# Four unused products of constants ahead of TensorE's wait for weighted rows, in the attention pass of a graph network

### Which function is being tuned?

```python
e = leaky_relu(a_src[src] + a_dst[dst], negative_slope=0.2)
m = segment_max(e, dst, num_segments=N)
p = exp(e - m[dst])
denom = segment_sum(p, dst, num_segments=N)
alpha = p / (denom[dst] + 1e-16)
out = segment_sum(alpha[:, :, None] * h[src], dst, num_segments=N)
```

### Which lines change?

Ahead of the two waits of each batch of four products, TensorE first waits until the bank of the first product is free (a wait that stood ahead of the product itself, and still does), and then makes four products of 128x128 constants in f32 into that bank. Nothing reads them.

```diff
+        FILL = 4
...
+            def keep_busy(bank):
+                for _ in range(FILL):
+                    nc.tensor.matmul(ps[:, bank, 0:P], g.ident[:, :], g.upto[:, :], start=True, stop=True)
...
                     ch = GB * m - 40 + sl
                     if sl % U == 0:
+                        from_first(pe, added, ch - 3)
+                        keep_busy(sl % U)
                         pe.wait_ge(ohf_ready, SB * m - 10 + sl // U + 1)
                         pe.wait_ge(by_dve, SB * m - 10 + sl // U + 1)
                     pe.wait_ge(by_act, ch + 1)
```

### What does the profiler show before the change?

How to read it: one execution, slowest core, us unless ns; L and a number is a source line. 1 busy time by engine, 2 the same in 40 slices (tenths; PEclk the granted TensorE clock), 3 DMA queues, 4 the chain that set the end, 5 groups by cost and what they waited for, 6 DMA issues and landing times. The chain is left out here.

```text
span 6025.9 us, 70000 instructions
## 1 busy us (share of the span) xinstructions
PE 4239.1 (70%) x18152; PEld 3136.2 (52%) x18152; DVE 2770.9 (46%) x7322; ACT 1979.7 (33%) x5006; POOL 2277.1 (38%) x2356
## 2 busy tenths in 40 slices
PE   4376766667643049972307999999999997629992
PEld 3244444444423038861105777677777885616651
DVE  2488888888886211114305777533332332610104
ACT  1244444444531013320004666433333332211112
POOL 0366666666647767767772000100010000030004
PEclk8656566665665559986758999999999998759996
DMA  2643434343320137752102333533335332121212
GB/s 86 199 123 109 114 109 114 109 114 108 86 64 0 56 113 210 211 172 80 31 0 74 103 99 100 182 101 100 103 113 164 97 98 70 45 85 56 74 45 92
DMA packets 618026, 603.74 MB, mean 100 GB/s; under 512 B 151544, under 2 KB 541081, under 8 KB 617651
## 3 DMA queue, kind: packets, MB, share of 16 engines
q1 hardware_dynamic: 501064, 333.49, 18.6%
q0 software_dynamic: 110320, 259.57, 14.6%
q10 hardware_dynamic: 6268, 6.40, 0.3%
HBM read 428.62 MB, written 171.37 MB: 100 GB/s over the span
## 5 line engine op out<-in xcount | busy, mean ns | idle before, releaser
L1932 PE MATMUL gl_ps<-hp,gl_wide 128*128 128x512 f32 x7203 | 1735.8, 398 | 298.3 <-ACT gl_wide L1991 290.8
L1932 PEld LDWEIGHTS gl_ps<-hp,gl_wide 128*128 128x128 f32 x7203 | 1345.7, 188 | 631.5 <-ACT gl_wide L1991 295.1
L1024 PE MATMUL gs_ps<-gs_rows,gs_ohf 128*128 128x260 f32 x1760 | 871.3, 621 | 400.2 <-DVE gs_rows L1177 354.2
L911 POOL DMA_INDIRECT gs_rows<-gtable,gs_idx x880 | 912.0, 1036 | 578.4 <-PE gs_ps L1024 303.0
L1991 ACT CAST gl_wide<-gl_adj 128x512 fp32r<-128x512 uint8 (+2 forms) x1274 | 757.4, 596 | 1073.6 <-PE gl_ps L1932 709.1
L1292 POOL DMA_INDIRECT adj<-value,place x832 | 853.2, 1025 | 310.9 <-issue 269.4
L1024 PEld LDWEIGHTS gs_ps<-gs_rows,gs_ohf 128*128 128x128 f32 x1760 | 442.5, 292 | 514.8 <-issue 436.8
L1991 DVE CAST gl_wide<-gl_adj 128x512 fp32r<-128x512 uint8 (+2 forms) x637 | 262.1, 412 | 723.1 <-PE gl_ps L1932 667.3
L1894 POOL DMA_DIRECT2D parts<-gl_parts x98 | 56.9, 581 | 1224.8 <-DVE gl_parts L2071 1214.3
L961 ACT ACTIVATE gs_rows<-gs_rows 128x64 f32<-128x64 f32 x1760 | 488.0, 338 | 0.0
L2037 DVE TENSOR_TENSOR gl_cs<-gl_cs,gl_adj 128x512 f32<-128x512 f32 (+2 forms) x624 | 411.6, 660 | 60.8 <-DMA gl_adj<-adj 5.0
(11 more groups left out here) (379 smaller groups left out, 5215.9 us busy)
## 6 DMA issues: line engine op xcount, KB each, us to landing
gl_adj<-adj SPq DMA_DIRECT2D x1617, 64.0 KB, 1.9
m_w<-in_L_ffn_W SPq DMA_DIRECT2D x114, 512.0 KB, 5.1
adj<-gs_zero SPq DMA_DIRECT2D x49, 784.0 KB, 4.5
parts<-gl_parts POOLq DMA_DIRECT2D x98, 384.0 KB, 3.0
hp<-parts POOLq DMA_DIRECT2D x14, 1792.0 KB, 9.6
gl_own<-parts POOLq DMA_DIRECT2D x147, 128.0 KB, 3.5
n_w<-in_L_ffn_w SPq DMA_DIRECT2D x16, 1024.0 KB, 11.9
slots<-gs_zero SPq DMA_DIRECT2D x3, 4864.0 KB, 19.3
```

What stands on the lines that cost most here:

```text
L911: pool.indirect_dma_start(rows[:, z, k, :], None, g.gtable, bass.IndirectOffsetOnAxis(idx[:, z, k:k + 1], 0)).then_inc(landed[z], 16)
L1024: nc.tensor.matmul(ps[:, sl % U, 0:D + HEADS], ohf[:, (sl // U) % 2, sl % U, :], slot_row(z, sl)[:, 0:D + HEADS], start=True, stop=True).t ...
L1932: ins = nc.tensor.matmul(ps[:, bank(n, u), :], wide[:, (NT * n + j) % WR, u * P:(u + 1) * P], hp[:, j, :], start=j == 0, stop=j == NT - 1)
```

### How fast was the old version?

| What | Before |
|---|---|
| time, median of 3 | 6029.81 us (6025.09 to 6033.91) |
| the profiled execution: time, span | 6027.5 us, 6025.9 us |
| first and last start of the products of L1024 | 277.0 us, 1740.4 us |
| stretch 900 to 1050 us: TensorE busy, granted clock | 104.23 us, 0.65 |
| the same stretch: VectorE, ScalarE, GpSimd busy | 121.20, 73.07, 91.38 us |
| L1024, matmul instructions (two for one f32 product) | 1760, 871.3 us busy |
| L1177 before L1024: idle time of TensorE | 354.2 us, 194 times |

### What happened to the run time?

The kernel needs nearly the same time, 0.14% more.

The changed kernel takes 6039.0 us (median of 40 runs) against 6029.4 us before (40 runs), a ratio of 1.0014 with a 95% interval of 1.0010 to 1.0019: 9.6 us slower, small but outside the noise.

What follows compares the result with a forecast made beforehand. VectorE was taken to pace the attention pass. Up to 29 us saved on its waits for products, a few us more on transposes, less 5 to 10 us of overrun, gave about 25 us less: 6004 us, range 5955 to 6065 us.

Steps and rivals of the forecast that it cites:

- VectorE paces the pass and TensorE matters through its latency alone: Attention pass: VectorE busy 121.20 of 150 us, more than any other engine; TensorE waits for it nearly every batch, 297.0 us.
- The clock would rise to 0.8 or more, as the engine idles less: TensorE's granted clock in the attention pass, about 0.6 before, was to rise, ending products about 0.5 us sooner.
- Four products would take 2.0 us at the lower and 1.2 us at the upper level: Estimated time of each added batch, set by weight loads: 4 x 0.50 us or 4 x 0.30 us, against 1.8 us waits.
- Half of a 47.9 us wait of the sums for a product, 29 us over the pass, would be saved: VectorE's sums wait for TensorE's products 47.9 us in 1200 us, 58 us over the pass; up to half was to go.
- A few us more from the transposes that VectorE waits for: Extra saving of a few us, from TensorE's transposes reaching the waiting VectorE sooner at the higher clock.
- Overrun of the constants at slots 0 and 4 would cost 5 to 10 us: Where TensorE's waits at slots 0 and 4 are shorter than the added products, some 5 to 10 us come back.
- The strongest way to the other side: Clock stays near 0.65, batches start 0.5 us later, half reach VectorE: 55 us added, 6085 us; slower by over 0.2%: 0.30.

### Why was the prediction wrong?

It forecast 25 us less, 6004 us; the kernel took 6039.0 us, 9.6 us more than before. The main cause is one place in each group of 16 slots: TensorE's transposes of the scores, which VectorE's running maximum waits for, stand right behind the work of slot 0, and the constants put there hold them back by about 0.64 us on average in the groups in which TensorE is at the lower level of its clock (1.2 GHz). Of 52 groups, 27 waited 1.22 us instead of 0.58 us (+17.2 us), and 14 groups brought to the upper level (2.4 GHz), where the wait is nil, gave back 8.3 us: together +8.8 of the pass's +10.2 us. With constants at slot 0 alone the kernel took 6040.6 us, the whole loss; with the transposes moved ahead of slot 0's work and all constants kept it took 5997.8 us.

That the constants, and not the wait that was moved with them, cause the loss is read from the traces: TensorE is still in the constants when the weighted rows are ready. Leaving the constants out did not give the time back. The moved wait alone delayed the product of slot 0 by 0.10 us in every group and took 6035.6 us against 6031.2 us before on that chip; with neither at slot 0 the kernel took 6036.2 us against 6032.9 us, no measurable difference.

The measured time lies in the stated range of 5955 to 6065 us by luck: the only way by which the prediction came to a slower kernel was a clock that stays low, and it rose.

- **VectorE paces the pass and TensorE matters through its latency alone: right.** The clock rose by 0.26, and outside the one line that waits for the transposes no pair of VectorE's instructions that follow each other gained more than 2.2 us over the pass.
- **The clock would rise to 0.8 or more, as the engine idles less: the rise is right, the reason is not.** It went from 0.64 to 0.90 between 300 and 1500 us, while TensorE's busy time stayed (823.6 and 826.6 us of 1200 us). Nor does the clock follow the busy time in the kernel with the moved wait alone: 858 us busy, granted 0.55. The Trainium skill says in "TensorE: Matmul & The Clock Gate", section "Loop structure matters more than you think", that a long DMA wait between every matmul makes TensorE go cold and that dense work keeps it warm. This case's trace agrees in direction, though the longest waits here were for VectorE and not for a DMA: the longest one ahead of a matmul fell from 3.9 to 2.9 us as the clock went from 0.64 to 0.90.
- **Four products would take 2.0 us at the lower and 1.2 us at the upper level: right.** They took 2.06 and 1.13 us in the batches shown, 2.05 and 1.14 us on average.
- **Half of a 47.9 us wait of the sums for a product, 29 us over the pass, would be saved: this step failed.** Most of that wait was not one for TensorE. The profile had put down to TensorE the idle time of a register load of VectorE (0.93 us on average, once per group), since a product ended during it. With a faster TensorE the label changed and the time stayed: the waits put down to TensorE and to nothing sum to 65.5 us before and 67.8 us after. The kernels with the transposes first bear this out: 5997.8 us with the constants at a clock of 0.88, and 5994.1 us without them at 0.66. What the faster TensorE did save VectorE outside the transposes is 2.2 us, at slot 8.
- **A few us more from the transposes that VectorE waits for: the right place, with the wrong sign and weight.** It was treated as a remark, and no delay of the transposes by the constants ahead of them was reckoned. It was the only large wait of VectorE for TensorE, 23.9 us before, and the overrun of the constants falls on it in full: in the group shown TensorE had 0.87 us of idle time there before, and the constants take 2.06 us.
- **Overrun of the constants at slots 0 and 4 would cost 5 to 10 us: mis-sized and misplaced.** It cost 17.2 us, at slot 0. At slots 4, 8 and 12 VectorE adds the products only two slots later, and apart from the place behind slot 0 no pair of its instructions grew by more than 2.1 us over the pass.
- **The strongest way to the other side, a clock that stays low and 6085 us, outside its own range: not what happened.** The time was lost at a high mean clock, in the groups that were still at the lower level at this place.

What stays open: the register load of VectorE ahead of the add of slot 6 was longer on average in every kernel with constants or the moved wait, by 0.02 to 0.07 us per group (1 to 4 us in all), and shorter in the kernel that only had the transposes first. Its cause was not tried. Nor was it tried which of TensorE's gaps let the clock fall ahead of slot 0.

### What carries over to other kernels?

Unused products put into TensorE's waits raised its granted clock here, from 0.64 to 0.90, but a faster engine pays only where another engine waits for it: find that place first, with the wait's own duration, and look at what stands behind the filler in program order, not only at what it stands ahead of. A wait named by the profile is checked by asking whether the named operation is the one needed; here it was the product of another slot, and a register load ahead of the add was the cause. Where one operand is ready early and its consumer paces the kernel, moving that one piece of work ahead of the wait (33 to 39 us here) beats making the engine faster.

### What did the runs show of the hardware that was not expected?

- One wait more ahead of the product of slot 0, already satisfied when it is reached, delayed that product by 0.10 us in every group: the waits were packed otherwise, and an instruction that only waits came to stand behind the weighting, which ends last (product 0.10 us after the weighting before, 0.21 us with the wait alone).
- The granted clock of a stretch says little about the place that counts: with constants at slot 0 alone the clock was 0.67 from 300 to 1500 us and 28 of 52 groups were at the upper level at the transposes; with constants at the three other slots it was 0.82, and 2 groups were, or 8 where the moved wait stayed at slot 0.
- The granted clock did not follow the busy time: from 300 to 1500 us TensorE was busy 823.6 us at 0.64 before, 826.6 us at 0.90 with the change, and 858.0 us at 0.55 with the moved wait alone.
- A register load in VectorE's queue between two instructions took 0.34 to 1.2 us, about 0.93 us on average, once per group ahead of the add of slot 6, and is shown in the views only as idle time of that add.
